# Sorted expert rows as fp16 halves with integer places, loaded into six homes

## The diff under test

A sorted row now holds 128 fp16 high halves, 128 fp16 low halves, the place as an unsigned number, and the weight. The halves are made before the scatter (ScalarE the high, VectorE or GpSimd the low ones), so the turn is four half-precision products with an fp16 identity, and one engine copies the turned halves out. The second copy of the rows is made by DMA. The fill is gone: eight DMAs write one tile of pads behind the last row of each expert. Row homes are six instead of two; since ScalarE takes the weight and the scatter its index from the home, a home is loaded again only when its tile's results have landed. In the routing part, the last batch's path is marked by GpSimd, the statistics are split in two, and the order of ScalarE's, VectorE's and TensorE's steps changes; the VectorE part of the shared expert is placed between the steps of the tile table, and VectorE makes some of its high halves.

```diff
-CAPACITY = B * S
+CAPACITY = B * S + ET
-FILL_ROWS = 13
+POOL_PATH = B - 1
+ROW_HOMES = 6
...
+        row_hi = row_and_place[:, :, 0:H // 2].bitcast(F16)
+        row_lo = row_and_place[:, :, H // 2:H].bitcast(F16)
+        y2 = x_sb
...
+            def pad(first):
+                rows = sorted_dram.ap()[first, :].rearrange("(p n) d -> p n d", n=PARTS)
+                sp.dma_start(rows, padding[:]).then_inc(pads_out, 16)
+
+            sp.wait_ge(ffn_const_ready, 1)
+            pad(slice(PAD_ROW, PAD_ROW + ET))
+            for b in range(B):
+                if b:
+                    sp.wait_ge(row_lo_ready, b)
+                else:
+                    sp.wait_ge(row_lo_by_pool, 1)
+                sp.dma_start(row_and_place2[:, batch_tiles(b), 0:H], row_and_place[:, batch_tiles(b), 0:H]
+                             ).then_inc(second_in[b], 16)
+            sp.wait_ge(ends_ready, 1)
+            for e in range(E):
+                pad(bass.ds(sp.value_load(end_row[0:1, e:e + 1], min_val=0, max_val=PAD_ROW - ET), ET))
+
             sp.wait_ge(table_ready, 2)
+            sp.wait_ge(pads_out, 16 * (E + 1))
             sp.wait_ge(scattered, 16 * TOP * TILES)
-            for k in range(SLOTS):
-                load(k, k)
-            for j in range(SLOTS, EXPERT_TILES):
-                sp.wait_ge(xT_in_psum, j - SLOTS + 1)
-                sp.wait_ge(place_kept, j - SLOTS + 1)
-                load(j, j % SLOTS)
-                if j == SLOTS:
+            for j in range(EXPERT_TILES):
+                if j >= ROW_HOMES:
+                    done = j - ROW_HOMES
+                    sp.wait_ge(y_row_out[done % Y_SLOTS], 16 * PARTS * (done // Y_SLOTS + 1))
+                load(j, j % ROW_HOMES)
+                if j == ROW_HOMES:
                     sp.wait_ge(bias_cleared, 1)
...
-            def keep_place(j):
-                pool.wait_ge(x_row_in[j % SLOTS], 16 * (j // SLOTS + 1))
-                pool.tensor_copy(result_weight[:, j * PARTS:(j + 1) * PARTS], x_row[:, j % SLOTS, :, H + 1])
-                pool.tensor_copy(result_place[:, j * PARTS:(j + 1) * PARTS], x_row[:, j % SLOTS, :, H]
-                                 ).then_inc(place_kept, 1)
...
             for j in range(EXPERT_TILES):
-                if j + ahead < EXPERT_TILES:
-                    keep_place(j + ahead)
-                pool.wait_ge(place_kept, j + 1)
                 pool.wait_ge(y_row_ready, j + 1)
                 for n in range(PARTS):
-                    place_of = result_place[:, j * PARTS + n:j * PARTS + n + 1]
+                    place_of = x_row[:, j % ROW_HOMES, n, H:H + 1].bitcast(U32)
                     pool.indirect_dma_start(
...
             deviation(0)
             normalise(0)
             deviation(1)
+            turned_high(0)
+            high_rows(0)
+            deviation(2)
+            squash(0)
             normalise(1)
-            turned_high(0)
-            deviation(2)
             deviation(3)
-            squash(0)
+            turned_high(1)
             normalise(2)
-            turned_high(1)
             normalise(3)
             turned_high(2)
             turned_high(3)
+            high_rows(1)
             squash(1)
-            act.wait_ge(zeroed, 16)
+            high_rows(2)
+            high_rows(3)
...
-                pe.wait_ge(x_row_in[k], (j // SLOTS + 1) * 16)
-                for n in range(PARTS):
-                    mm = pe.transpose(banks[XT_BANKS[k]][:, n * P:(n + 1) * P], x_row[:, k, n, 0:H], ident[:])
+                home = j % ROW_HOMES
+                pe.wait_ge(x_row_in[home], (j // ROW_HOMES + 1) * 16)
+                for half in range(HALVES):
+                    for n in range(PARTS):
+                        mm = pe.matmul(banks[XT_BANKS[k]][:, half * ET + n * P:half * ET + (n + 1) * P],
+                                       x_row[:, home, n, half * H // 2:(half + 1) * H // 2].bitcast(F16), ident16[:],
+                                       start=True, stop=True)
                 mm.then_inc(xT_in_psum, 1)
...
-            def x_low(j, k):
-                dve.wait_ge(xT_hi_ready, j + 1)
-                dve.tensor_tensor(xT_lo[:, k, :], banks[XT_BANKS[k]][:, 0:ET], xT_hi[:, k, :], ALU.subtract
-                                  ).then_inc(xT_ready, 1)
+            def keep_turned(j, k):
+                dve.wait_ge(xT_in_psum, j + 1)
+                dve.tensor_copy(xT[:, k, :], banks[XT_BANKS[k]][:]).then_inc(xT_by_dve, 1)
```

More of the change, by code:

```diff
@@ L116, in build @@
         minus_one = sb("minus_one", [P, P], F16)
+        ident16 = sb("ident16", [P, P], F16)
         eps = sb("eps", [P, 1])
@@ L133, in build @@
         x2 = sb("x2", [P, TILES, H])
-        padding = x2[:].rearrange("p n d -> p (n d)")[:, 0:FILL_ROWS * (H + 2)]
+        padding = sb("padding", [P, PARTS, H + 2])
         def piece(n):
@@ L201, in build @@
         unused = sb("unused", [P, E])
+        end_row = sb("end_row", [1, E], U32)
         skipped = sb("skipped", [1, EXPERT_TILES, E])
@@ L235, in build @@
         y_row, at = within(arena_d, at, (Y_SLOTS, PARTS, H))
-        xT_hi, at = within(arena_d, at, (SLOTS, ET), F16)
         S_LAST = at
-        xT_lo, at = within(arena_a, TILES * P, (SLOTS, ET), F16)
+        xT, at = within(arena_a, TILES * P, (SLOTS, HALVES * ET), F16)
+        x_row, at = within(arena_f, B * S, (ROW_HOMES, PARTS * (H + 2)))
+        x_row = x_row.rearrange("p k (n d) -> p k n d", n=PARTS)
         hid_lo, at = within(arena_g, 0, (SLOTS, HALVES, I * PARTS // HALVES), F16)
@@ L346, in build @@
         slots_ready = sem("slots_ready")
+        ends_ready = sem("ends_ready")
         table_ready = sem("table_ready")
-        zeroed = sem("zeroed")
+        pads_out = sem("pads_out")
         scattered = sem("scattered")
-        second_rows = sem("second_rows")
-        place_kept = sem("place_kept")
-        x_row_in = [sem(f"x_row_in{k}") for k in range(SLOTS)]
+        row_hi_ready = sem("row_hi_ready")
+        row_lo_by_pool = sem("row_lo_by_pool")
+        row_lo_ready = sem("row_lo_ready")
+        second_places = sem("second_places")
+        second_in = [sem(f"second_in{b}") for b in range(B)]
+        pool_held = sem("pool_held")
+        path_by_pool = sem("path_by_pool")
+        x_row_in = [sem(f"x_row_in{k}") for k in range(ROW_HOMES)]
         xT_in_psum = sem("xT_in_psum")
-        xT_hi_ready = sem("xT_hi_ready")
-        xT_ready = sem("xT_ready")
+        xT_by_dve = sem("xT_by_dve")
+        xT_by_act = sem("xT_by_act")
         up_done = sem("up_done")
@@ L365, in build @@
         s_hi_ready = sem("s_hi_ready")
+        s_hi_by_dve = sem("s_hi_by_dve")
         s_hid_ready = sem("s_hid_ready")
@@ L439, in read_results, with cast_by_dve, casts_by_act @@
                                  ).then_inc(by_token_in[b], 16)
+        def cast_by_dve(n):
+            return n >= 3 and n % 3 == 0
+        def casts_by_act(n):
+            return sum(not cast_by_dve(k) for k in range(n + 1))
         def summed(n):
@@ L519, in load @@
                              ).then_inc(x_row_in[k], 16)
+            def pad(first):
[13 more added lines that the diff above has]
+                pad(bass.ds(sp.value_load(end_row[0:1, e:e + 1], min_val=0, max_val=PAD_ROW - ET), ET))
             sp.wait_ge(table_ready, 2)
+            sp.wait_ge(pads_out, 16 * (E + 1))
             sp.wait_ge(scattered, 16 * TOP * TILES)
-            for k in range(SLOTS):
-                load(k, k)
-            for j in range(SLOTS, EXPERT_TILES):
-                sp.wait_ge(xT_in_psum, j - SLOTS + 1)
-                sp.wait_ge(place_kept, j - SLOTS + 1)
-                load(j, j % SLOTS)
-                if j == SLOTS:
+            for j in range(EXPERT_TILES):
[4 more added lines that the diff above has]
+                if j == ROW_HOMES:
                     sp.wait_ge(bias_cleared, 1)
-                if j < SLOTS + TILES:
-                    t = j - SLOTS
+                if j >= ROW_HOMES and j < ROW_HOMES + TILES:
+                    t = j - ROW_HOMES
                     sp.dma_start(bias_of_tile[t * E:(t + 1) * E, t * H:(t + 1) * H], down_b).then_inc(bias_in, 16)
@@ L580, in _ @@
             pool.memset(same_token[:], 1.0)
-            pool.memset(padding, 0.0)
+            pool.memset(padding[:], 0.0)
             pool.memset(not_earlier[:], 0.0)
@@ L599, in _ @@
             pool.memset(same_token[:, :, 0], 0.0)
-            pool.memset(padding.rearrange("p (r d) -> p r d", d=H + 2)[:, :, H], float(TOP * B * S))
+            pool.iota(padding[:, :, H].bitcast(U32), pattern=[[0, PARTS]], base=TOP * B * S, channel_multiplier=0)
+            pool.affine_select(out=ident16[:], in_=ident16[:], compare_op=ALU.not_equal, fill=1.0, base=0,
+                               pattern=[[-1, P]], channel_multiplier=1)
             pool.affine_select(out=not_earlier[:], in_=not_earlier[:], compare_op=ALU.is_ge, fill=-1.0, base=-1,
@@ L632, in _ @@
-            for b in range(B - 1):
```

(148 more changed lines are left out.)

66 lines of the change are left out of this document (16 added, 50 removed).

## The computation

```python
x = x + dtw_align(ctx_1024, layernorm(x))      # per batch: distance table, path, sum of context rows on the path
xf = layernorm(x).reshape(2048, 128)
scores = sigmoid(xf @ gate_w + bias)           # 8 experts
top_scores, top_idx = top_k(scores, 2)         # divided by their sum -> w (2048, 8), two entries a row
eo = gelu(xf @ up_w[e] + up_b[e]) @ down_w[e] + down_b[e]      # hidden size 512
combined = sum_e 0.1 * w[:, e] * eo
shared = 0.1 * (gelu(xf @ sw_up + sb_up) @ sw_down + sb_down)
out = x + (shared + combined) / (max|shared + combined| + 1e-6)
```

## Where the time went without the edit

| what | value |
|---|---|
| median of 3 runs | 276.46 us (275.49 to 277.88) |
| profiled execution, its span | 275.91 us, 274.2 us |
| busy: TensorE, VectorE, ScalarE, GpSimd | 173.8, 188.6, 139.2, 106.2 us |
| chain that ended last: `expert_dram` scatters L664, `sorted_dram` scatters L643 | 14%, 11% of the span |
| first `sorted_dram` scatter starts, last one starts | 131.97 us, 173.22 us |
| from one of those scatters to the next | 1.27 us |
| GpSimd's copy of the last batch's rows between them (L629) | 0.74 us, from 142.10 us |
| slots of the second routing ready | 139.50 us |
| last result scatter lands | 255.39 us |
| fill of `sorted_dram` | one DMA, 8450 KB, 30.1 us |
| two result scatters of successive tiles start | 205.94 us, 208.81 us |

### One profiled run, no edit

How to read it: one execution, slowest core, us unless ns; L and a number is a source line. 1 busy time by engine, 2 the same in 40 slices (tenths; PEclk the granted TensorE clock), 3 DMA queues, 4 the chain that set the end, 5 groups by cost and what they waited for, 6 DMA issues and landing times.

```text
span 274.2 us, 5316 instructions
## 1 busy us (share of the span) xinstructions
PE 173.8 (63%) x1281; PEld 113.5 (41%) x1282; DVE 188.6 (69%) x931; ACT 139.2 (51%) x349; POOL 106.2 (39%) x203
## 2 busy tenths in 40 slices
PE   1591069460793002494377895089999999998791
PEld 0340024120331001383221332059999999996440
DVE  2852999999990770798895557048888888872044
ACT  5541048330570303149639982057888888882033
POOL 8400040000000002301687777315888888877000
PEclk9998558955698555555567999569999999999977
DMA  6003999999455000000011111123233332200545
GB/s 195 17 1 97 109 281 389 419 418 362 111 96 84 4 1 1 1 2 1 30 49 49 51 58 49 48 63 82 81 95 90 90 86 90 86 8 3 159 147 153
DMA packets 35522, 28.49 MB, mean 104 GB/s; under 512 B 15059, under 2 KB 31281, under 8 KB 35493
## 3 DMA queue, kind: packets, MB, share of 16 engines
q1 hardware_dynamic: 29190, 13.93, 20.7%
q10 hardware_dynamic: 3807, 9.98, 9.3%
q0 software_dynamic: 2496, 4.24, 4.7%
HBM read 12.57 MB, written 16.48 MB: 106 GB/s over the span
## 4 chain that ended last, share of the span: by engine, by line
DVE 30%; POOL 27%; issue 15%; PE 10%; DMA 9%; ACT 3%; DVEq 1%; ACTq 1%; SPq 1%; POOLq 0%
POOL expert_dram L664 14%; POOL sorted_dram L643 11%; DVE arena_b L1137 7%; DVE edge L1128 4%; DVE arena_f L1132 3%; PE bank L1074 3%; DVE arena_c L1129 3%; DVE arena_f L1139 2%; PE bank L880 2%; DVE stats L1083 1%; PE bank L882 1%; DMA arena_c<-expert_dram 1%; PE bank L916 1%; DMA choice_dram<-arena_f 1%; POOL result_weight L650 1%
## 5 line engine op out<-in xcount | busy, mean ns | idle before, releaser
L664 POOL DMA_INDIRECT expert_dram<-arena_d,result_place x46 | 47.7, 1036 | 13.9 <-issue 12.2
L825 ACT ACTIVATE arena_f<-bank,tile_bias 128x256 f32<-128x256 f32 x92 | 36.2, 475 | 1.9 <-PE bank L983 1.2
L981 PE MATMUL bank<-down_hi,arena_d 128*128 x184 | 33.1, 220 | 1.3 <-DVE arena_g L1399 1.3
L982 PE MATMUL bank<-arena_a,up_hi 128*128 128x256 f16 (+1 forms) x108 | 33.1, 306 | 0.0
L1399 DVE TENSOR_TENSOR arena_g<-arena_f,arena_d 128x512 f16<-128x512 f32 x46 | 31.9, 694 | 1.6
L983 PE MATMUL bank<-down_hi,arena_g 128*128 x184 | 32.8, 219 | 0.0
L982 PE MATMUL bank<-down_lo,arena_d 128*128 x184 | 32.8, 219 | 0.0
L618 POOL COPY met_at<-arena_b 32x3 f16 (+1 forms) x26 | 3.9, 181 | 68.6 <-DVE arena_b L1197 64.4
L1137 DVE TENSOR_TENSOR_SCAN arena_b<-arena_c,edge,arena_a 64x33 f32<-64x33 f32 x92 | 25.6, 278 | 4.6 <-DMA arena_a<-dist_dram 4.6
L1397 DVE CAST arena_d<-arena_f 128x512 f16<-128x512 f32 x46 | 19.6, 427 | 9.0 <-ACT arena_f L825 7.3
L981 PE MATMUL bank<-arena_d,up_hi 128*128 128x256 f16 x92 | 25.5, 277 | 0.1
(11 more groups left out here) (241 smaller groups left out, 458.8 us busy)
## 6 DMA issues: line engine op xcount, KB each, us to landing
sorted_dram<-x ACTq DMA_DIRECT2D x1, 8450.0 KB, 30.1
arena_g<-sorted_dram SPq DMA_DIRECT2D x23, 130.0 KB
arena_d<-in_L_ffn_up_w SPq DMA_DIRECT2D x6, 256.0 KB, 5.0
arena_d<-in_L_ffn_down_w SPq DMA_DIRECT2D x5, 256.0 KB, 5.5
x_sb<-in_x SPq DMA_DIRECT2D x4, 256.0 KB, 4.5
arena_b<-expert_dram SPq DMA_DIRECT2D x4, 256.0 KB, 5.0
arena_c<-expert_dram ACTq DMA_DIRECT2D x4, 256.0 KB, 5.7
out<-x_sb SPq DMA_DIRECT2D x4, 256.0 KB, 2.3
```

The costliest lines, as they stand in the source:

```text
L664: pool.indirect_dma_start(out=expert_dram.ap(), in_=y_row[:, j % Y_SLOTS, n, :], in_offset=None, out_offset=bass.IndirectOffsetOnAxis(ap=p ...
L825: last = act.activation(hid[:, k, m, cols], banks[UP_BANK + HALVES * k + m][:, cols], ACT.Gelu, bias=bias, scale=1.0 / WSCALE)
L981: pe.matmul(o, a_hi, b_hi, start=start, stop=False)
L982: pe.matmul(o, a_hi, b_lo, start=False, stop=False)
```

## On the chip

The edit cost 5.6% of the run time.

| | before | after |
|---|---|---|
| median of 10 runs | 275.26 us (273.42 to 278.58) | 290.22 us (287.89 to 294.03) |
| ratio | 1 | 1.0558, 95% interval 1.0509 to 1.0607 |
| profiled execution, its span | 275.91 us, 274.2 us | 291.69 us, 290.0 us |
| first sorted scatter starts | 131.97 us | 130.88 us |
| first scatter of the second routing starts | 143.01 us | 142.16 us |

The ratio compares fast executions alone: 5 of the 12 of the changed kernel, the profiled one among them, were over 1.5% above its fastest and are left out of it, at granted clocks like those of the others (about 0.80).

The account below looks back on a forecast made before the run. TensorE, without idle time, was taken to bound the 23 expert tiles until late loads stall it: 276.5 + 8.4 of stalls - 1 gained in front = 284, rounded down to 283 us, range 275.5 to 288.

Parts of the forecast that it names:

- The ring: Expert tiles, from tile 6 on: load j waits until results of tile j-6 have landed, so turn(j) comes 1.4 us late.
- The round trip: Expert tiles: from the end of down(j-6) until tile j's rows are loaded, 8.45 us, against TensorE's 7.05 us.
- its five terms: To first result scatter 1.68 us, to the second 1.28, landing 2.3, until SyncE issues the load 1.06, load 2.15.
- six stalls of 1.4 us: Tiles 6 to 22: one stall in three tiles, 8.4 us, a pitch of 3.34 instead of 2.87 us.
- The gain in front: Before the expert tiles: 0.74 us copy between scatters goes, first scatter about 1.5 us earlier; 1 us of gain counted.
- as the forecast had feared: Second routing may end after the first eight scatters, as ScalarE has an added table load and casts ahead of it.
- Taking two copies a tile off GpSimd: Expert tiles: it shortens an engine that isn't the limit; TensorE has no idle time there.
- The half-precision turn: Expert tiles: four half-precision products instead of two fp32 ones, expected to take about the same 0.21 us.
- taking away the 8.4 MB fill: Before the expert tiles: the fill runs under VectorE's scan, so its going gains nothing.

## Review

### Why the direction was right and the size wrong

The main cause of the slowdown is the condition under which a row home is loaded again. For tile j, let turn(j) be TensorE's transposes of its rows and down(j) its second layer. In the changed kernel tile j's rows may be loaded only when the results of tile j-6 have landed in DRAM, because weight and index are read from the home. With that condition alone put back to "turned, and its places copied out", and all else of the change left in (GpSimd's copies of weight and place come back with it), the kernel took 277.09 us, 1.0003 of the kernel before, against 290.22 us. With seven homes instead of six it took 278.28 us, with five 320.36 us (one run); the kernel before took 276.9 us beside these runs.

**The ring was found, rightly.** The forecast said that TensorE would reach turn(j) 7.05 us after down(j-6), sooner than results can land and new rows arrive, and that a stall would come every third tile. The trace has it: the first result scatters of tiles 0, 1 and 2 start at 190.67, 193.52 and 196.39 us, that of tile 3 only at 203.15 us, and TensorE stands 2.88 us in front of turn(6). Between tiles it stands in front of a turn eight times, 9.2 us in all. Counted from the start of one product to the start of the next, ten of the 17 turns from turn(6) on come late, by 10.9 us in all.

**The round trip was mis-sized: 8.45 us forecast, 9.15 us measured.** This is the term of the sum that failed first. From the end of down(j-6) to the start of a late turn(j) TensorE's timeline has 8.35 to 10.29 us, 9.15 us on average over the ten. The time of the tiles says the same: from tile 3 to tile 19 a tile takes 3.60 us (57.59 us for 16), three tiles hold one trip plus the turn and `down` (1.56 us without a stall), and 3 x 3.60 - 1.56 = 9.2 us. The forecast took a scatter's landing (2.3 us) and a load (2.15 us) from rows of quiet moments, one of each; its five terms add up to 8.47 us, and the load's row has 2.04 us, which changes nothing here. In the ring, the time from the start of a tile's second scatter to the issue of the load behind it had been put at 3.36 us; over the 17 reloads it was 3.77 us on average and 3.12 to 5.37 us in single ones. From the issue of the load to the late turn it was 2.5 us on average. One scatter took 4.40 us to land (225.82 us), one load 3.98 us (195.12 us). In a ring with no slack the tiles behind wait too. With five homes the same way took 8.1 to 9.0 us, so the trip is no constant.

The Trainium skill, page "DMA: Bandwidth & Descriptors", section "Anatomy of one DMA", puts the fixed part of a DMA that GpSimd issues at about 2.0 us, most of it the receipt of the write. The shortest scatters here agree (2.15 us for the last result scatter), without showing the receipt; for those of 4 us no run here shows the cause.

**The stalls cost more than their length.** The forecast had counted six stalls of 1.4 us, 8.4 us, and nothing behind them; 15.1 us were lost over the tiles. From TensorE's timeline they are 10.9 us of late turns and 4.2 us of slower products behind them. The slower products are seen best behind the first and longest stall. Each row has a stretch, its length, the busy time of TensorE, of its weight loads, of VectorE, ScalarE and GpSimd (x instructions), then the granted clock, the DMA share and GB/s:

```profile
196.20:199.15 2.95, 0.07 (x2) 0.01 (x1) 2.15 (x4) 1.01 (x3) 2.17 (x2) 1.00 0.31 91
199.15:200.35 1.20, 1.20 (x17) 1.08 (x18) 0.69 (x1) 0.00 (x0) 0.00 (x0) 1.00 0.16 55
200.35:203.90 3.55, 3.55 (x26) 2.88 (x25) 0.00 (x0) 1.46 (x4) 0.75 (x1) 0.52 0.30 77
203.90:206.00 2.10, 2.10 (x35) 2.04 (x34) 2.02 (x4) 1.59 (x4) 1.22 (x2) 1.00 0.10 33
```

TensorE stands idle, works for 1.2 us at a granted clock of 1.00, and then for 3.55 us at 0.52, that is, at the lower level of 1.2 GHz. Products of `up` start 0.21 us apart there instead of 0.11, and the `down` and `up` of this time take 2.13 and 2.46 us instead of 1.34 and 1.31, 1.9 us more. First scatters of tiles 2 and 3 are 6.76 us apart and those of tiles 3 and 4 3.98 us, where 2.87 + 1.4 = 4.3 us and 2.87 us were forecast. Behind the nine later, shorter stalls the clock stayed at 1.00, but `down` took 1.56 to 1.63 us instead of 1.34, 2.3 us in all; what slows it isn't shown. With the ring's condition taken away the 15.1 us were gone: the same 22 tile pitches took 63.33 us, as before the change.

**The gain in front was a loss.** Forecast was 1 us gained before the expert tiles; measured were 2.0 us lost. The first scatter did start 1.1 us earlier and the second routing's first one 0.85 us earlier (142.16 instead of 143.01 us); as the forecast had feared, GpSimd now waits there for the routing, 1.21 us. Then the 24 scatters of the second routing took 33.24 instead of 30.21 us from first start to last, because one took 3.39 us while VectorE ran its new subtractions (the low halves of the rows) directly followed by those of the shared expert. With the two new subtractions held back by one scatter each, and what hangs on them with them, that scatter took 0.95 us and the 24 took 30.9 us. The forecast had costed the new VectorE work by its own duration alone, off the chain, and didn't ask what it does to GpSimd.

The Trainium skill, page "SBUF — State Buffer", section "SBUF: two separate sides", says that VectorE and GpSimd share a pair of SBUF ports by an exclusive lock, which a VectorE operation with two SBUF inputs takes against a GpSimd operation that reads SBUF. The subtractions have two such inputs. The traces agree in part: in all six profiles, scatters that start 0.1 to 0.5 us into a single subtraction end 0.83 or 0.84 us behind it, and one that was under way before a pair of them took 0.98 us. They don't show the lock itself, nor why the scatter of 3.39 us waited for four subtractions where, with the new ones held back, another waited only for the first of three.

**Terms that held.** The direction came from the ring, as forecast, and wasn't luck. Taking two copies a tile off GpSimd gained nothing: with them back, and the old condition, the tiles stand at 2.87 us as before. The half-precision turn takes 0.22 us where no load is late (190.36 to 190.58 us), 0.21 had been expected. Nor did taking away the 8.4 MB fill, which ran under the alignment, bring anything that shows: the first scatter is 1.1 us earlier for all changes before it together.

### What to carry to other kernels

When a buffer's release is moved to a later event, write down the whole way from its last use to its next content (compute, scatter issue, landing, wait, load issue, load), and compare it with the time in which the consumer comes round again; here one home more or less was worth 12 us less and 30 us more. Take landings and loads for that sum as means over many rows of the busy stretch, not from one quiet row, and add what the stalls do to the work behind them. VectorE work that is off the chain isn't free if GpSimd issues scatters beside it.

### What the runs showed of the hardware that was not expected

- An indirect scatter of 128 rows, 0.96 us by itself, took 3.39 us in all four profiles in which it started in the first of four VectorE subtractions without a gap. Started 0.1 to 0.5 us into a single one (0.69 us long) it took 1.06 to 1.37 us and ended 0.83 or 0.84 us behind it, in all six profiles. Started in the first of three without a gap, once, it took 1.37 us.
- An idle time of TensorE of 2.88 us, behind 7.7 us of work at a granted clock of 1.00 (188.50 to 196.20 us), was followed, 1.2 us into the work that came next, by 3.55 us at a granted clock of 0.52 (200.35 to 203.90 us), and then by 1.00 again. With shorter stalls every few tiles the stretch from 203.9 to 270 us had 1.00.
- Behind each of nine shorter stalls (0.1 to 1.7 us from start to start), at a granted clock of 1.00, TensorE's next 24 products took 1.56 to 1.63 us instead of 1.34.
- The landing of a result scatter took 2.1 to 4.6 us, 2.3 in the median, and a load of 130 KB took 1.9 to 4.0 us, 2.1 in the median.
